# Another order of instructions in the six-layer windowed attention stage of a chain of small blocks

**Trace summary.** How to read it: one execution, slowest core, us unless ns; L and a number is a source line. 1 busy time by engine, 2 the same in 40 slices (tenths; PEclk the granted TensorE clock), 3 DMA queues, 4 the chain that set the end, 5 groups by cost and what they waited for, 6 DMA issues and landing times. The chain is left out here.

```text
span 826.9 us, 19641 instructions; the slowest of 8 cores (820.8 to 826.9 us)
## 1 busy us (share of the span) xinstructions
PE 713.2 (86%) x7717; PEld 495.8 (60%) x7765; DVE 584.8 (71%) x1174; ACT 521.9 (63%) x1167; POOL 388.7 (47%) x515
## 2 busy tenths in 40 slices
PE   6878989898989989998999898678899778999973
PEld 4754676567657756775676567456766563444761
DVE  3659987997799599868987897236499377666055
ACT  3325867777677777776777687358387385545632
POOL 2607754675567376635855574069430295111000
PEclk9798999999999999999999999777998695666996
DMA  7302010123105110601050110030200104000000
GB/s 228 134 19 62 2 48 1 46 69 115 36 12 135 48 46 2 182 2 46 24 160 1 46 48 2 5 98 2 84 1 2 36 19 103 1 1 1 7 2 13
DMA packets 16716, 38.98 MB, mean 47 GB/s; under 512 B 5992, under 2 KB 10344, under 8 KB 14448
## 3 DMA queue, kind: packets, MB, share of 16 engines
q1 hardware_dynamic: 16624, 37.72, 16.4%
HBM read 24.21 MB, written 0.26 MB: 30 GB/s over the span
## 5 line engine op out<-in xcount | busy, mean ns | idle before, releaser
L1015 POOL TENSOR_TENSOR wb_work<-wb_work,wb_tab 128x256 f32<-128x256 f32 x192 | 158.5, 850 | 53.9 <-DVE wb_work L941 53.3
L762 PE MATMUL bank<-wb_w_qkv,wb_ysh 128*128 128x512 f32 x192 | 103.9, 624 | 5.2 <-DVE wb_ysh L1085 3.6
L1020 POOL TENSOR_TENSOR wb_work<-wb_work 128x512 f32<-128x512 f32 x48 | 63.3, 1319 | 74.4 <-DVE wb_work L949 73.5
L861 ACT ACTIVATE wb_work<-bank 128x512 f32<-128x512 f32 x96 | 56.9, 592 | 56.3 <-PE bank L762 55.6
L949 DVE TENSOR_TENSOR wb_work<-wb_work,wb_tab 128x512 f32<-128x512 f32 x96 | 82.1, 855 | 0.2
L768 PEld LDWEIGHTS bank<-ident,wb_work 128*128 128x128 f32 x384 | 44.6, 140 | 50.6 <-DVE wb_work L954 26.6
L1026 POOL TENSOR_TENSOR wb_pr<-wb_pr,wb_den 128x512 f32<-128x512 f32 x48 | 50.0, 1042 | 51.1 <-DVE wb_den L971 51.1
L935 DVE TENSOR_REDUCE wb_ss<-wb_work 128x8 f32<-128x512 f32 x96 | 65.2, 679 | 11.8 <-ACT wb_work L861 11.7
L941 DVE SCALAR_TENSOR_TENSOR wb_work<-wb_rn,bank 128x512 f32<-128x512 f32 x96 | 65.1, 679 | 10.3 <-ACT wb_rn L867 8.3
L796 PE MATMUL bank<-wb_kt,wb_qt 64*32 64x64 f32 x3072 | 55.1, 223 | 16.5 <-issue 6.4
L768 PE MATMUL bank<-ident,wb_work 128*128 128x128 f32 x384 | 59.8, 278 | 9.2 <-DVE wb_work L954 9.2
(11 more groups left out here) (456 smaller groups left out, 1707.4 us busy)
## 6 DMA issues: line engine op xcount, KB each, us to landing
wb_w_qkv<-in_L_ffn_Wqkv SPq DMA_DIRECT2D x6, 1536.0 KB, 10.1
wb_vs<-wb_v SPq DMA_DIRECT2D x12, 768.0 KB, 5.3
wb_w_o<-in_wb_wo SPq DMA_DIRECT2D x6, 512.0 KB, 10.5
sk_operands<-sk_PQ SPq DMA_DIRECT2D x4, 512.0 KB, 7.4
wb_w<-in_L_ffn_W SPq DMA_DIRECT2D x6, 341.0 KB, 10.6
wb_vs<-wb_v SPq DMA_DIRECT2D x12, 128.0 KB, 5.7
wb_w<-in_wb_w SPq DMA_DIRECT2D x6, 192.0 KB, 10.0
wb_scales<-in_wb_scales SPq DMA_DIRECT2D x6, 128.0 KB, 5.6
```

The source lines that it names most:

```text
L762: e.matmul(self.B[n % 2][:, :], self.ysh[:, 128 * t:128 * t + 128], w.w_qkv[:, l % 2, f:f + 512], start=True, stop=True).then_inc(self.qk. ...
L861: e.activation(self.sq[:, n % 2, :], self.B[n % 2][:, :], ACT.Square).then_inc(self.squared.sem, 1)
L1015: a = e.tensor_tensor(rb[:, :, o:o + 32], hat[:, :, s:s + 32], tab[:, l % 2, 2 * j + 1, t:t + 1, o:o + 32].to_broadcast([128, 8, 32]), ALU ...
L1020: e.tensor_tensor(ra, ra, rb, ALU.add).then_inc(self.rotated[0].sem, 1)
```

**Timings so far.**

- time, median of 3 runs: 829.42 us (828.31 to 832.7)
- profiled execution: 828.67 us, span of its slowest core 826.9 us
- spans of the 8 cores: 820.8 to 826.9 us
- TensorE busy: 713.2 us, 86%
- VectorE busy: 584.8 us, 71%
- ScalarE busy: 521.9 us, 63%
- GpSimd busy: 388.7 us, 47%
- six-layer stage: from about 58 us on

**Reference program.**

```python
def attn_layer(x, Wqkv, qs, ksc, Wo):
    b, n, _ = x.shape
    qkv = x @ Wqkv
    q, k, v = jnp.split(qkv, 3, -1)
    sh = lambda t: t.reshape(b, n, HEADS, DIM_HEAD).transpose(0, 2, 1, 3)
    q, k, v = (sh(q), sh(k), sh(v))
    q = l2norm(q) * qs
    k = l2norm(k) * ksc
    freqs, scale = rotary_tables(n)
    cos, sin = (jnp.cos(freqs), jnp.sin(freqs))
    q = q * cos * scale + rotate_half(q) * sin * scale
    inv = 1.0 / scale
    k = k * cos * inv + rotate_half(k) * sin * inv
    out = local_attention(q, k, v)
    out = out.transpose(0, 2, 1, 3).reshape(b, n, INNER)
    return out @ Wo

def ffn_layer(x, g, bln, W1, b1, W2, b2):
    mu = x.mean(-1, keepdims=True)
    var = ((x - mu) ** 2).mean(-1, keepdims=True)
    xn = (x - mu) / jnp.sqrt(var + 1e-05) * g + bln
    hg = xn @ W1 + b1
    a, gate = jnp.split(hg, 2, -1)
    return a * jax.nn.gelu(gate, approximate=False) @ W2 + b2
```

**Modification.** The table of beats of the six-layer stage has other numbers; everything else stays. The same instructions are issued on the same tiles, in another order on each engine.

```diff
 WINDOW_BEATS = {
-    "period": 53.78, "lag": 19.52, "part": 2.52, "qk": 4.37, "square": 0.62, "ss": 1.92, "rnorm": 2.86, "hat": 3.02, "cos": 4.66,
-    "sin": 6.3, "rot": 7.03, "turn": 7.11, "turned": 8.46, "values": 2.25, "next_values": 2.85, "v_copy": 1.8, "unit0": 11.95,
-    "unit1": 16.52, "unit2": 21.23, "unit3": 25.83, "max": 1.95, "exp": 2.99, "sum": 3.64, "norm": 5.61, "p_turn": 5.98, "p_copy": 7.57,
-    "av": 8.53, "o_copy": 10.4, "out0": 32.51, "out1": 37.73, "ffn": 39.82, "centre": 0.48, "y1": -8.38, "ln_square": 2.91, "var": 2.84,
-    "rstd": 6.12, "ln_norm": 6.77, "up": 7.48, "gelu": 10.11, "gated": 9.46, "down": 9.61, "y2": 13.93, "table": 2.33, "move": -26.19,
+    "period": 54.28, "lag": 19.22, "part": 2.51, "qk": 4.24, "square": 1.32, "ss": 1.13, "rnorm": 3.31, "hat": 2.81, "cos": 4.52,
+    "sin": 7.4, "rot": 6.06, "turn": 7.07, "turned": 9.04, "values": 2.94, "next_values": 2.14, "v_copy": 2.16, "unit0": 12.06,
+    "unit1": 16.26, "unit2": 21.13, "unit3": 26.21, "max": 1.14, "exp": 3.98, "sum": 3.52, "norm": 6.45, "p_turn": 6.57, "p_copy": 8.11,
+    "av": 9.03, "o_copy": 10.61, "out0": 33.5, "out1": 38.64, "ffn": 39.9, "centre": 1.06, "y1": 6.5, "ln_square": 2.68, "var": 3.57,
+    "rstd": 5.96, "ln_norm": 3.88, "up": 9.26, "gelu": 10.52, "gated": 9.39, "down": 9.67, "y2": 13.46, "table": -1.23, "move": -5.56,
 }
```

**Predicted.** The prediction took the six-layer stage, with TensorE 88% busy, to pass its gain through whole; minus 5, minus 2 and plus 3 us made about minus 4 from 829.4 us, so 825.5 us, range 815 to 839.

**After the run.** New time over old: 0.9844, so faster.

The changed kernel took 816.75 us (median of 4 runs, 816.14 to 845.36) beside 828.98 us for the kernel before; the ratio is 0.9844 (95% interval 0.9812 to 0.9876), so 1.6% faster. The profiled execution took 816.72 us, with a span of 814.9 us on its slowest core and 807.8 to 814.9 us over the cores.

A forecast was written before the change was run, and what follows sets the result against it.

The forecast's parts named there:

- the stage lies from 58 to 590 us: The change acts only in the six-layer stage, taken to run from about 58 us to 590 us.
- TensorE is 88% busy, so that only part of a wait can be won: Six-layer stage: TensorE busy 470.0 of 532.0 us, so only a sixth of the rotary sums' 29 us of latency was counted.
- what the six layers win passes through whole: The last stage orders the program's end, so all the six layers win or lose reaches the total time.
- the key parts' rotary sums, one place earlier: On VectorE, each key part's rotary sum (L954) moves ahead of the reduction (L935) before it: minus 5 us.
- The share of a sixth: Part counted as won of 29 us of latency, forty-eight key parts times 0.6 us: minus 5 us.
- the sum y1 leaves a busy place: On VectorE, the 0.42 us sum leaves its place ahead of the normalisation; half of 12 x 0.34 us, minus 2 us.
- the centring product comes 1.6 us later: On TensorE, it goes behind the score product, starting about 1.6 us later; about 0.5 us per layer stays, plus 3 us.
- The way to the other side: One sequence's feed-forward chain bounds; 1.6 us passes on in all six layers, earlier sum waits for GpSimd: near 838 us; slower 0.29.

The follow-up runs named there:

- six more swaps: Kernel before with the new order around the GELU, plus rotary sums one place earlier on VectorE and later-half swaps on TensorE and ScalarE; ratio 0.9948.

**Why the prediction was right in its direction and wrong in its working.**

The prediction said 825.5 us, a gain of 4 us, by three swaps: the rotary sums of the key parts earlier on VectorE, the sum y1 (a layer's input and attention output) later on VectorE, and the centring product of the layer norm later on TensorE. The kernel took 816.75 us instead of 828.98 us: faster, inside the stated range of 815 to 839 us, by three times the forecast gain. The direction came out right by luck, since the three swaps that were to carry the gain won no steady time when they stood alone.

**The main cause.** The measured gain is that of a set of orders that fit each other on TensorE, ScalarE and VectorE, and no engine's part of it gains alone. With the new order on VectorE only the kernel was 0.7% slower than before, on TensorE only 2.1%, on ScalarE only 2.6%, on TensorE and ScalarE together 1.6%; with all three it is 1.6% faster. The gain is in two parts. The steady time of a layer fell from 76.5 to 74.4 us, 2.1 us in each of five periods, about 10.5 us. And in the middle of the stage (spells that began between 80 and 505 us) TensorE's clock was at 1.2 GHz for 6.4 us before, as a mean of the cores, and on no core after; a spell of 3.4 us lengthened its layer from 76.5 to 77.7 or 77.9 us, so 6.4 us are about two spells and 2.4 us of time. Together that is 12.9 us of the 13.0 us by which the mean stage shortened (473.1 to 460.1 us). The second part is shown by a run: with only the order around the second sequence's GELU new on the kernel before (GELUs ahead of an exponential on ScalarE, gated products earlier on VectorE, down products earlier on TensorE), the stage shortened by 2.7 us, the period stayed at 76.4 us, and no such spell was left. The first part is shown only as a joint one. It needs the order around the GELU (taken back from the changed kernel, the period rose to 77.3 us and more, the time by 1.9%), but that order with six more swaps still stood at 76.2 us, 0.5% faster than before. Which of the remaining swaps it takes stays open: untried in such a set are the later centring product and y1, a value product ahead of the third attention unit's transposes and products, and on ScalarE the roots and squares of the layer norm ahead of those of the parts.

**That the stage lies from 58 to 590 us: wrong.** It ended at 535.3 us on the slowest core. The prediction read its end from the page by eye. TensorE is busy 92% of the true stage where the trace has all its records, so the reading that it has little idle time to give was not hurt.

**That TensorE is 88% busy, so that only part of a wait can be won: right as far as it goes.** The profile's idle time of TensorE in layers 1 to 4 is 4.9 us a layer before and 3.8 us after on core 1. It draws the products overlapping; counted from the spacing of their starts, beyond the usual spacing of the same two products, the waiting of a layer without a spell fell from 7.5 to 5.5 us, 2.0 of the 2.1 us. As the products are the same, this says how the time went and not why. Nor did all waits shrink: over the stage on core 1 TensorE's idle time fell from 12.0 to 3.6 us ahead of the down products, from 8.8 to 4.9 us ahead of the parts' transposes and from 4.3 to 1.0 us ahead of those of the softmax, and rose from 3.6 to 9.3 us ahead of the first product of the scores and from 5.2 to 9.5 us ahead of the projections.

**That what the six layers win passes through whole: right.** What follows the stage took 291.6 us before and 291.8 us after, on the slowest core of each.

**That the key parts' rotary sums, one place earlier, give minus 5 us: wrong.** The transposes' wait for these sums, from which the term was taken, did fall in the changed kernel, from 26.6 to 14.3 us, but a kernel with the three foreseen swaps alone measured 0.9987 of before (0.9927 to 1.0046) and kept a shortest period of 76.4 us. There the transposes' wait for that sum fell from 25.9 to 18.4 us on core 1, nearly as far as in the changed kernel (16.7 us), while the down products' wait rose from 12.0 to 14.7 us and the sum itself from 709 to 790 ns: 13 of its 48 took 0.98 to 1.23 us, each beside a GpSimd product. The step that failed is counting a share of a wait as time won: the engines wait for each other in a ring, and part of the freed time is seen again at other waits of it. The share of a sixth was taken from no row, and the count was too high as well: by the two tables of beats only three of the four key parts of a layer, 36 of 48, have a reduction that their sum passes.

**That the sum y1 leaves a busy place, minus 2 us: not seen.** It was part of the same run of three swaps, which won no steady time.

**That the centring product comes 1.6 us later, and plus 3 us of that stay: too high in the one layer read.** In the third layer of the slowest core of each kernel the centring product started 1.41 us after the sum it reads began (268.86 to 270.27 us) before, and 2.69 us after it (265.39 to 268.08 us) in the changed kernel: 1.3 us later, near the forecast. The variance product behind it came 4.21 and 4.10 us after that sum, so nothing was passed on. The way to the other side, by which the 1.6 us would be passed on in all six layers and the time end near 838 us, fails by the same rows in that layer; and VectorE's wait for GpSimd ahead of the rotary sums was 0.8 us over the whole stage.

These are the rows of that place in the changed kernel (timeline, slowest core):

```profile
261.77 0.69 DVE L954 TENSOR_TENSOR wb_work<-wb_work 128x512 f32<-128x512 f32 x1
262.37 0.68 DVE L935 TENSOR_REDUCE wb_ss<-wb_work 128x8 f32<-128x512 f32 x1
...
265.39 0.41 DVE L977 TENSOR_TENSOR wb_xs<-bank,y_all 64x256 f32<-64x256 f32 x1
...
267.05 1.10 PE L796 MATMUL bank<-wb_kt,wb_qt 64*32 64x64 f32 x64
268.08 0.70 PE L833 MATMUL bank<-wb_xs,centred 128*128 128x256 f32 x2
...
269.49 0.60 PE L836 MATMUL bank<-wb_work,mean_of 128*128 128x256 f32 x2
```

**The step that was missing.** The prediction priced single swaps and did not compare the orders around the GELU, where ScalarE's 1.28 us table load and three GELUs, VectorE's gated products and TensorE's down products follow each other. With that order alone on the kernel before, the down products waited 7.2 us less over the stage and the first product of the scores 6.0 us more, for the copy of transposed keys that ScalarE now makes later; so it carries only 2.7 us by itself, those of the clock. Yet without it the whole gain is gone.

**What to carry to other kernels.**

In a stage in which several engines hand work to each other in a fixed order, price an order change by the steady period of the whole ring, and not by shares of single waits: waits shortened at one place came up at others here (7.2 us less and 6.0 us more in the order around the GELU). Test such a change as a whole and by leaving one part out; adding one engine's part at a time would have thrown this one away, since each alone cost 0.7 to 2.6%. Look at the granted clock by stretch even where TensorE is about 90% busy: a few waits close together can be followed by a spell at half clock.

**What the hardware showed that I had not expected.**

TensorE's clock fell to 1.2 GHz in the middle of a stage in which it is about 90% busy. Of 206 such spells on the eight cores of the eleven kernels of this study, 196 began 22.2 to 25.7 us after the end of a layer of the first sequence, behind the GELU of the second, and the other ten, all in the kernel that adds six more swaps to the new order around the GELU, 7.6 to 10.0 us after it. TensorE had been busy 2.34 of 4.00 us ahead of one of them, and the granted clock was 0.57 in the next four. The place around the GELU decides how many fall there. Of 40 layer ends (five on each core) 40 were followed by a spell in the changed kernel with that place put back (3.17 us idle per layer ahead of the down products), 26 in the kernel with the three foreseen swaps (2.26 us), 15 in the kernel before (1.66 us), and none in the changed kernel and in the one with only that place new (0 and 0.27 us), although these two still waited 1.4 and 1.25 us ahead of the first product of the scores. The idle time ahead of the down products is not the whole of it: with the six more swaps it was 0, TensorE waited 1.8 us ahead of the scores, and nine spells fell. Nor do equal waits give equal clocks: core 1 of the kernel before was busy 2.34 of 4.00 us in the same stretch of the same layer and kept its full clock. The Trainium skill, "TensorE: Matmul & The Clock Gate", Part 1, has the gate throttled by default and released by activity, at half or full rate and nothing between, and its monitor free-running against the kernel's start; the records here agree in that they hold only those two rates, and cores that run the same program differing in whether a spell falls would be explained by that phase, which no run here isolates.

VectorE's and GpSimd's products last longer beside each other. On core 1 of the kernel before the cosine product on VectorE took 0.68 to 0.69 us in 49 of 96 cases, 36 of them with no GpSimd instruction beside it; it took 1.12 to 1.26 us in 24 cases, each with one beside it, and 0.78 to 0.97 us in the rest. GpSimd's sine products took about 0.73 us in 137 of 192 cases and 1.17 to 1.26 us in 50; with the new order 86 of them took over 1.1 us, and their mean rose from 850 to 928 ns. It cost little: the other engines waited 1.2 us for GpSimd over the stage before and 1.9 us after. The Trainium skill, "SBUF — State Buffer", section "SBUF: two separate sides", says that the two arbitrate for one port pair which the first to start holds for its whole instruction, also where VectorE's operation reads two inputs from SBUF, as this one does; the durations agree with a wait of that kind, but 13 of the short cosine products had a GpSimd instruction beside them too, and no run here isolates it.

The table load ahead of a GELU took 1.28 us, and the next operation began 0.01 us after its end.
